# The output projection of two narrow attentions behind the score pairs of its cycle, and operand clearing on GpSimd instead of VectorE

## What was changed

In the causal and the relative attention, join and joined leave their place between the first pieces pair and the second and go to the end of the cycle's items, behind its scores; the wide attention keeps its order. The six memsets of the relative attention's second operand set go from VectorE to GpSimd and count on a semaphore of their own (`filled`). The loads of later heads wait for `filled`; TensorE and VectorE wait only for the memset of the maxima tile.

```diff
@@ plan
+        behind = []
         for kind, follow, due, now in (("prep", "low", at(cycles, s + LEAD + PREP), 2), ("turn", "place", at(cycles, s + LEAD - 1), 3),
                                        ("join", "joined", at(cycles, s - LAG - JOIN), 3)):
             if due and due[now] and (projected or kind != "prep"):
-                items += [step(kind, due), step(follow, due)]
+                (behind if kind == "join" and (causal or relative) else items).extend([step(kind, due), step(follow, due)])
         items += pieces[1] if of else []
...
             items += scores
+        items += behind
@@ attend: sync
-                sp.wait_ge(cleared, 1 + len(ops.constants))
+                sp.wait_ge(filled, len(ops.constants))
                 ops.load(sp, score_ready, items)
@@ attend: tensor
-            pe.wait_ge(cleared, 1 + len(ops.constants))
+            pe.wait_ge(cleared, 1)
@@ attend: vector
             nc.vector.memset(maxima[:].bitcast(F32), 0.0).then_inc(cleared, 1)
-            for n, (rows, value) in enumerate(ops.constants):
-                dve.wait_ge(cleared, n + 1)
-                nc.vector.memset(rows.bitcast(F32), value).then_inc(cleared, 1)
-            dve.wait_ge(cleared, 1 + len(ops.constants))
+            dve.wait_ge(cleared, 1)
@@ attend: gpsimd
+            for n, (rows, value) in enumerate(ops.constants):
+                if n:
+                    pool.wait_ge(filled, n)
+                nc.gpsimd.memset(rows.bitcast(F32), value).then_inc(filled, 1)
```

More of the change, by code:

```diff
@@ L330, in attend @@
         names = ("score_ready slot_ready exp_done masked chosen out_ready outT_done maxima_ready row_step recip_step cleared "
-                 "added").split()
+                 "filled added").split()
         (score_ready, slot_ready, exp_done, masked, chosen, out_ready, outT_done, maxima_ready, row_step, recip_step, cleared,
-         added) = (m.sem(f"{tag}_{n}") for n in names)
+         filled, added) = (m.sem(f"{tag}_{n}") for n in names)
         slot_free = [m.sem(f"{tag}_slot_free{k}") for k in range(SLOTS)]
```

## The computation

```python
h = tok(x, token_W, pe)                                  # one-hot embedding, position row
h = h + attn0(layernorm(h))      # "relative": 4 heads of 16, content score + rel_shift(position score)
h = h + ffn0(layernorm(h))       # inside it: "causal" attention (4 heads of 16, 2 of keys, rope), then 8 gated experts, top 2
h = h + attn1(layernorm(h))      # "wide": 8 heads of 64, not causal
h = h + ffn1(layernorm(h))       # 8 GELU experts, top 2
# each attention, per batch entry and head:
#   p = softmax(score); ctx = p @ v; out += ctx @ Wout[head]
```

## Where the time went without the edit

| what | value |
|---|---|
| median of 3 runs (lowest to highest) | 3036.48 us (3031.85 to 3037.06) |
| the profiled execution's own time | 3033.9 us |
| its span in the profile | 3032.2 us |
| TensorE (PE) busy | 2578.5 us, 85% of the span |
| VectorE (DVE) busy | 1865.0 us, 62% |
| ScalarE (ACT) busy | 1309.5 us, 43% |
| GpSimd (POOL) busy | 441.4 us, 15% |
| relative attention, 204 to 1010 us: PE, DVE, ACT, POOL busy | 697.81, 446.98, 336.27, 259.15 us of 806 |
| causal attention, 1095 to 1385 us: PE, DVE, ACT, POOL busy | 231.25, 219.36, 166.47, 63.90 us of 290 |
| wide attention, 1690 to 2860 us: PE, DVE busy | 1140.45, 768.27 us of 1170 |

### Profiler output for the unedited kernel

The page is one execution under the profiler, slowest core; times in us unless marked ns, Lnnn a source line. Parts: engine busy times, 40 slices in busy tenths (PEclk is TensorE's granted clock), DMA queues, the critical chain, the costliest instruction groups (busy, mean ns, idle before and its releaser), DMA issues. The chain is left out here.

```text
span 3032.2 us, 44686 instructions
## 1 busy us (share of the span) xinstructions
PE 2578.5 (85%) x16776; PEld 1491.4 (49%) x16776; DVE 1865.0 (62%) x3651; ACT 1309.5 (43%) x2520; POOL 441.4 (15%) x1166
## 2 busy tenths in 40 slices
PE   5768898889989578884885999999999999999667
PEld 4335666666666233443444455555555555555344
DVE  3645555555554578874774666666666666666544
ACT  0213444444445135553432454555555555555434
POOL 0212333333334212221000000000000000000000
PEclk9999999999999569996996899999999999999879
DMA  0370220222200123200000000000000000000000
GB/s 30 127 151 1 50 50 10 41 50 50 50 1 1 39 42 41 35 1 25 1 1 8 1 1 1 1 1 1 1 1 1 1 1 1 1 1 1 1 18 13
DMA packets 25405, 64.64 MB, mean 21 GB/s; under 512 B 12905, under 2 KB 13868, under 8 KB 20044
## 3 DMA queue, kind: packets, MB, share of 16 engines
q1 hardware_dynamic: 25196, 61.79, 10.4%
HBM read 30.13 MB, written 9.44 MB: 13 GB/s over the span
## 5 line engine op out<-in xcount | busy, mean ns | idle before, releaser
L1128 DVE TENSOR_REDUCE wide_part<-psum 128x1 f32<-128x512 f32 x1024 | 657.3, 683 | 106.3 <-PE psum L1111 101.0
L429 ACT ACTIVATE wide_probs<-psum 128x512 f32<-128x512 f32 x1024 | 528.8, 604 | 401.3 <-PE psum L1123 373.5
L396 PE MATMUL psum<-wide_probs,X 128*64 128x512 f32 x2048 | 495.8, 605 | 0.0
L955 DVE TENSOR_REDUCE relative_part<-psum 128x1 f32<-128x512 f32 x360 | 233.1, 686 | 246.8 <-PE psum L931 147.6
L1111 PE MATMUL psum<-XH,wide_QH 64*128 64x512 f32 x1024 | 242.2, 465 | 28.8 <-DVE wide_part L1128 28.1
L396 PEld LDWEIGHTS psum<-wide_probs,X 128*64 128x64 f32 x2048 | 124.3, 136 | 230.5 <-issue 148.8
L526 POOL TENSOR_TENSOR H<-H,wide_scaled 128x256 f32<-128x256 f32 x64 | 46.9, 733 | 1185.1 <-DVE wide_scaled L471 1185.1
L1119 PE MATMUL psum<-wide_QH,XH 64*128 64x512 f32 x512 | 201.9, 394 | 0.0
L1118 PE MATMUL psum<-wide_QH,XH 64*128 64x512 f32 x512 | 201.6, 394 | 0.0
L1122 PE MATMUL psum<-wide_QH,XL 64*128 64x512 f32 x512 | 201.3, 393 | 0.0
L1123 PE MATMUL psum<-wide_QH,XL 64*128 64x512 f32 x512 | 201.2, 393 | 0.0
(11 more groups left out here) (308 smaller groups left out, 5238.6 us busy)
## 6 DMA issues: line engine op xcount, KB each, us to landing
rel_L<-turned SPq DMA_DIRECT2D x32, 512.0 KB, 12.1
turned<-rconst_staged SPq DMA_DIRECT2D x32, 256.0 KB, 2.4
rel_Q<-rel_R SPq DMA_DIRECT2D x48, 128.0 KB, 5.5
rel_K<-rel_R SPq DMA_DIRECT2D x48, 128.0 KB, 5.9
causal_Q<-turned SPq DMA_DIRECT2D x42, 128.0 KB, 5.3
causal_K<-turned SPq DMA_DIRECT2D x18, 128.0 KB, 5.9
ids<-tokens_dram SPq DMA_DIRECT2D x1, 2048.0 KB
rconst_turn<-rel_turn_dram SPq DMA_DIRECT2D x1, 2048.0 KB, 10.2
```

What stands on the lines that cost most here:

```text
L396: last = nc.tensor.matmul(m.bank(O_BANK)[g * W:(g + 1) * W, seen:], ops.values_of(i.g, i.y * GROUP + r), probs[(i.cycle * GROUP + r) % AHE ...
L429: nc.scalar.activation(probs[n % AHEAD][:, seen:], m.bank(S0 + n % SBANKS)[:, seen:], ACT.Exp).then_inc(exp_done, 1)
L955: return nc.vector.tensor_reduce(out, bank, axis=AX.X, op=ALU.max)
L1128: ops.maximum = lambda i, r, bank, out: nc.vector.tensor_reduce(out, bank, axis=AX.X, op=ALU.max)
```

## Forecast, written ahead of the run

TensorE sets the pace, waiting at a few places for VectorE to free a PSUM bank, or for memsets at the relative attention's head. 8.8 + 1 + 4 = about 14 us off 3036.5 gives 3022 us, range 3009 to 3031.

## On the chip

New time over old: 0.9839, so faster.

The changed kernel takes 2987.3 us (median of 4 runs, 2985.76 to 2989.98) against 3036.43 us (median of 4, 3031.85 to 3037.06): a ratio of 0.9839, 95% interval 0.9826 to 0.9853, 49 us less. The forecast was 3022 us with a range of 3009 to 3031: the direction was right, the size was not.

A forecast was written before the change was run, and what follows sets the result against it.

The forecast's parts named there:

- 8.8 us from the clearing: Head of the relative attention: without the six memsets on VectorE, TensorE's first matmul comes 8.8 us earlier, all on the path.
- 1 us from the relative attention, because the wait before the auxiliary scores stays: Relative attention: TensorE's 1.0 us wait for VectorE's maximum stays; 1 us gained where the division delays that maximum.
- 4 of 11 us from the causal attention: Causal attention: of TensorE's 11 us of waits for the join's bank, 4 us gained, as next pieces need both banks.
- A join ahead of the next pieces starves VectorE by 0.7 us per chunk, 3072 us: Way to a slower kernel, both attentions: VectorE starved 0.7 us per chunk, 45 us less 9, 3072 us; slower 0.07.

## Looking back

### Why the prediction was too small

The change takes 49 us off (3036.43 to 2987.3 us). Three parts make it, and the forecast of 14 us had only the first one right. Alone against 3038.39 us, the clearing on GpSimd took the kernel to 3028.78 us, the join moved in the relative attention alone to 3012.44 us, and in the causal attention alone to 3020.84 us. These differences add up to 53 us; with intervals of 0.13 to 0.27% on each that does not contradict 49. **The largest part, the main cause of the miss, is TensorE's clock in the relative attention: the old order let it fall to half speed in ten of 28 chunks (512 queries each), 21 us in all, and the new order in none.** Of the 35 us that the forecast missed, about 20 are this and about 14 are the causal attention.

- **"8.8 us from the clearing": right.** VectorE's six memsets held TensorE's start back. It came 9.60 us after the maxima memset began and now comes 0.33 us after it; alone the part measured 9.6 us. GpSimd's memset of a full tile took 1.80 us, as forecast, against VectorE's 1.76, and nothing was given back. The Trainium skill's page "GPSIMD Engine Reference" (section "Engine selection") has GpSimd at roughly line rate for one-input element work. A memset has no input, so that bears on it only loosely; 1.80 against 1.76 us is in line with it, and no run here times one-input work on both.
- **"1 us from the relative attention, because the wait before the auxiliary scores stays": the wait was read rightly, its price was not.** The forecast took TensorE's wait ahead of the auxiliary scores (the short score matmuls at the diagonal) as untouched by the move, and so worth nothing but 1 us. It stayed (31.6 us in 31 times before, 31.4 after), and a chunk at full clock takes 23.1 to 23.2 us in both orders. The failed step was to price that wait by its length and leave the clock behind it out of the sum: the term of 1 us measured 20.7 us in the stage's trace (790.2 to 769.5 us), and 26 us as a part of its own. In the old order the granted clock went to 0.50 behind that wait in ten chunks and made them 24.6 to 26.2 us long; the mean over 300 to 940 us was 0.97. In the new order it was 1.00. Filling the wait with unread matmuls in the old order, join unmoved, removed every such chunk and took 24 us off (3014.07 us). So the clock needs TensorE's idle time in that cycle to fall there; the division's place on VectorE and the join's bank, both unchanged in that run, do not suffice. The idle time does not suffice either, for the new order keeps it. Putting a copy of the join's eight 66-column matmuls back where the join had stood brought half clock back in five of 28 chunks, with the wait still 1.0 us: the join's short matmuls, close ahead of the wait, are part of what lets it fall. Why the clock fell in these ten chunks and not in the others stays open. The Trainium skill's page "TensorE: Matmul & The Clock Gate" (section "A second HAM failure mode: psum-queue depth-cycling") tells of a kernel whose short idle times between groups of matmuls, as it cycles through PSUM banks, make the clock swing between half and full; the trace agrees, with 1.0 us waits for a PSUM bank and clocks of 0.50 and 1.00.
- **"4 of 11 us from the causal attention": the term was measured on the wrong engine.** The forecast saw that VectorE would take the second pair's maxima while the join runs, but it took TensorE's waits for the join's bank (11 us) as the ceiling and counted 4 of them. They did vanish but for 0.2 us, and the stage gave up 17.9 us. VectorE paces it around the join: it stood idle for 1.39 us in the join's cycle until the join was done, and in the new order it idles for 0.78 us until the second pieces pair is done and takes those maxima while the join runs. That 0.61 us shows in the chunk times: 7.39, 10.23 and 13.09 us became 6.79, 9.63 and 12.45; the fourth of each head, whose cycle also holds a transposition of the maxima, went from 3.89 to 3.77. With the join only moved behind that pieces pair, still ahead of the scores, a head took 32.7 us against 32.6 with the join behind the scores and 34.6 before. The trace of the kernel before held this (VectorE idle for 47.8 us in 32 times before the reciprocal that starts the division; 14.4 us in 4 times after), and it did not enter the sum.
- **"A join ahead of the next pieces starves VectorE by 0.7 us per chunk, 3072 us": did not happen.** This was the forecast's way to a slower kernel. At the end of the cycle VectorE still has the second pair's maxima to take while the join runs; in the relative attention it does idle longer before the division (152 us in 32 times, 45 before), but off TensorE's path, since the chunk stayed at 23.2 us.
- The last 1 to 3 us (the wide attention and what surrounds it) stay unexplained.

### What to carry to other kernels

Where two engines feed each other through a few banks, read the idle time of both in the cycle that changes: in the causal attention the gain was the idle that VectorE lost (0.61 us in three chunks of four), while TensorE's waits alone showed 11 of the 17.9 us. Look at the granted clock in windows of a few us, not only in the stage's mean, since a mean of 0.97 hid ten stretches at half speed that cost 21 us; and compare the time of one and the same matmul, since the clock row can read 1.00 where the pair takes 0.80 in place of 0.50 us. Where TensorE had to wait, moving short matmuls away from the wait gave 26 us here, and filling it with work that nobody reads 24 us.

### What the runs showed of the hardware

Waits of TensorE of only 1.0 us, about 0.65 us behind 1.1 us of 66-column matmuls, were followed in ten of 28 chunks by a granted clock of 0.50 (1.2 of 2.4 GHz), 0.2 to 1.0 us after the wait ended. It stayed there for 3.4 to 3.5 us in six of them and for 6.9 us in four, although TensorE was busy all the time (5.00 of 5.00 us in the one shown). The fall does not come in each chunk: ten of 28 in the profile of the kernel before, nine to eleven in three other runs that kept that order in the relative attention, in partly different chunks. With the same wait of 1.0 us and the short matmuls 3.6 us behind it, it came in none of 28. 256 extra matmuls cost no time that the chunks show (22.95 to 23.19 us with them, as in the undisturbed chunks without) and saved 24 us. At the head of the relative attention the profile's clock rows read 1.00 while a pair of 512-column matmuls took 0.80 us, as it does at the half clock, against 0.50 us later.
